# Dummy matmuls on TensorE placed at two slots of a hand-written order, and four taken out, in a conv-attention, causal-attention and expert block kernel

## The chip, the cores and the metric

The kernel runs on the 8 cores of one Trainium2 chip. The cores don't talk to each other: each has 2 of the 16 images. The time is that of the slowest core, in device microseconds, and includes what lies around the first and the last instruction. Three runs of the kernel before gave 160.11, 160.43 and 160.45 us, with a median of 160.43.

## The reference

The input x is (16, 32, 32, 64) in float32, that is 16 images of 1024 tokens with 64 channels. What is computed, per image:

```python
h = group_norm(x) * gn_scale + gn_bias          # 16 groups of 4 channels
q, k, v = h @ wq + bq, h @ wk + bk, h @ wv + bv
w = softmax(q @ k.T / 8)                        # 1024 x 1024, no mask
x = x + (w @ v) @ wo + bo
t = x.reshape(1024, 64)
u = layer_norm(t)
t = t + softmax(causal(u @ Wq.T @ (u @ Wk.T).T / 8)) @ (u @ Wv.T)
u = layer_norm(t)
probs = softmax(u @ gate_w.T + gate_b, axis=tokens)   # 32 experts
vals, idx = top_k(probs.T, 8)                   # 8 tokens per expert
pooled = sum over the 8 tokens of vals * u[idx]
out_e = gelu(pooled @ weight1 + b1) @ weight2 + b2
t = t + scatter_add(idx, vals * out_e)
```

## The kernel before

**Stages.** A core holds both of its images, n = 0 and 1. Attention is done in six phases (`PHASES`): the first layer (s = 1) of image 0 and of image 1, then the causal layer (s = 2) of each image in two halves of the tokens. A phase is a row of score units. A unit is one bank of 512 columns or less: two matmuls write `scores` (L826 with the low parts of the split operands, L828 with the high parts), ScalarE takes the exponential into `probs` (L1073), and one or two units make an item whose two values matmuls add into `values_out` (L847). In front of each layer the row maxima are needed: a "piece" is one matmul of 512 columns into one of three banks of `maxima_in` (L800), reduced by VectorE (L1391). Then `r1b` and the like turn the maxima into rows (L779 on TensorE, L1383 on VectorE), without which the second half of the scores can't start. The gate, the choice of the top 8 and the experts form a tail after the last phase.

**The order.** Each engine's program is written out along one axis of slots: at each slot come, in this order, a score unit if one starts there (every 16th slot), the values item, the pieces, and the "sides" (everything small). `SIDES`, `LATER`, `PIECE_SLOTS` and `VALUE_SLOTS` say where. TensorE executes what it has in that order, so a matmul that must wait holds up all behind it. Around slot 53 TensorE's order is:

- slot 48 the fourth score unit (unit 3) of phase 0, 49 piece 12 of image 0, 50 `p1.proj2` of image 1 (L657, L658 into `proj_ps`), 51 piece 13, 52 `w` of image 1 (L699)
- slot 53 piece 14, slot 54 piece 15, slot 55 `w` of image 0 (L699, which waits for VectorE's L1291 of image 1)
- slot 56 `p1.proj3` of image 1 (L657, L658, which waits for VectorE's low part of `p1.proj2`, L1236), slots 57 to 59 the first pieces of image 1, the first of which waits until VectorE has reduced piece 15
- slot 60 `r1b` of image 0 (L779), slot 61 a piece, slot 64 the fifth score unit (which waits for L1383)

At the end of the axis the order is: 976 the last score unit, 977 the logits of image 0's second half, 980 the last values item, 983 `f2.rs1`, 986 `f2.out1`, 989 `moe.tr0` (transposes, L764), 992 `moe.lg0` (logits, L772), 995 `moe.tr1` with 20 dummies before it, 998 `moe.lg1` with 4 dummies before it, and behind the axis `token_sums(3)` (L858), 35 dummies ("turn") and the transposes of the gates (L923), which wait for VectorE's choice of the top 8 (L1458).

**Dummy matmuls.** `keep_warm` issues matmuls of 128 columns in bf16, with a zeroed operand `warm`, into `values_out` (L854). `WARM` says how many at which point. Nobody reads what they write.

Of the kernel before, what the change touches and what calls it, by code (L numbers as in the profile page):

```python
# [31 lines left out]
B, S, C = IMAGES // CORES, 1024, 64  # L32
P = 128
# [11 lines left out]
NST, NM, NP = 2, 3, 4  # L45
# [29 lines left out]
def units_of(d):  # L75
# [3 lines left out]
    if PHASES[d][0] == 2:  # L79
# [9 lines left out]
PIECES_2 = [(c, h, w) for c in range(NT)  # L89
            for h, w in ((0, (2 * (c % NJ) + c // NJ) // 2 + 1), (1, (2 * (c % NJ) + c // NJ + 1) // 2)) if w]  # L90
# [51 lines left out]
VALUE_SLOTS = [  # L142
    [113, 146, 178, 210, 241, 243, 245, 246],
    [337, 353, 369, 385, 418, 450, 482, 500],
    [545, 577, 609, 611],
    [657, 706, 738, 740],
    [801, 817, 849, 850],
    [929, 945, 961, 980],
]
# [15 lines left out]
HIDDEN_SLOT = 1015  # L165

WARM = {
    "start": 36, "project": 23, ("f2.rs1", 1): 0, ("f2.out1", 1): 0, ("moe.tr1", 1): 20, ("moe.lg1", 1): 4,
    "turn": 35, "hidden": 0, "sums": 13,
}  # L170

ROWS_BY_VECTOR = [("r1b", 0), ("r2b", 0), ("r2b", 1), ("r1a", 1), ("r1b", 1)]

# [114 lines left out]
def done(sem, *key):  # L288

    return COUNTS[sem, key if len(key) > 1 else key[0]]  # L290
# [23 lines left out]
def build_layers(nc, ctx, x, x_t, out, by_channel, bo, gate_b, image_mask, b1_rows, b2_rows, w1, w2, shape_masks,  # L314
# [3 lines left out]
    def sb(name, shape, dt=F32):  # L318
        return ctx.enter_context(nc.sbuf_tensor(name, shape, dt))

    def ps(name, shape):
        return ctx.enter_context(nc.psum_tensor(name, shape, F32))
# [9 lines left out]
    maxima_in = ps("maxima_in", [P, NM, HALF])  # L332
    values_out = ps("values_out", [P, HALF])
# [50 lines left out]
    warm = sb("warm", [P, P], BF16)  # L384
# [75 lines left out]
    def phase_of(slot):  # L460

        for d in range(len(PHASES)):
            u, rest_of = divmod(slot - PHASE_START[d], GRAIN)
            if 0 <= u < len(UNITS[d]) and not rest_of:
                yield d, u

    def sides(engine, slot):

        for name, n in sorted(SIDES, key=SIDES.get):
            if SIDES[name, n] + LATER[engine].get((name, n), 0) == slot:  # L470
                yield name, n

    def pieces(slot):
        for (s, n), at in PIECE_SLOTS.items():
            for p, k in enumerate(at):
                if k == slot:
                    yield s, n, p

    def items(table, slot):
        for d, at in enumerate(table):  # L480
            for i, k in enumerate(at):
                if k == slot:
                    yield d, i
# [52 lines left out]
    def add_rows(eng, ops, d, i):  # L536
# [17 lines left out]
        if i == 1:  # L554

            for (lo, _), (start, _) in zip(spans, map(part_cols, ITEMS[d][0])):
                if lo > start:
                    ops.tensor_tensor(total[:, start:lo], base[:, start:lo], ones_f[:, 0:1].to_broadcast([P, lo - start]),
                                      ALU.mult)
# [57 lines left out]
    def tiles_of_bank(r):  # L617
        return slice(r * SUM_TILES, (r + 1) * SUM_TILES)

    def sums_of_tiles(r):  # L620

        return sum_banks[r].rearrange("p (t b c) -> p b t c", b=B, c=C)
# [25 lines left out]
    def _(pe):  # L648
# [133 lines left out]
        def piece(s, n, p):  # L782

            c, h, w = PIECES[s][p]
            if s == 1:

                pe.wait_ge(proj_low[n], low_count(n, 2 if h else 0))
                pe.wait_ge(proj_high[n], 4 if c >= NJ else 2)
            if s == 2:

                pe.wait_ge(proj_step, done("proj_step", "p2.tr", n, "lb"))
                pe.wait_ge(query_high, 2 * n + (2 if c >= NJ else 1))

            for v in earlier("maxima_taken", s, n, p, back=min(p + 1, NM)):
                pe.wait_ge(maxima_taken, v)
            t = 2 * (c % NJ) + c // NJ
            diagonal = s == 2 and h == t % 2
            if diagonal:
                pe.matmul(maxima_in[:, p % NM, (w - 1) * P:w * P], ident_b[:, :], mask_q[:, :], start=True, stop=True)
            pe.matmul(maxima_in[:, p % NM, 0:w * P], queries[s][n][:, c * P:(c + 1) * P],  # L800
                      keys[s][n][:, h * HALF:h * HALF + w * P], start=not diagonal, stop=True,
                      skip_group_check=diagonal).then_inc(maxima_ready, 1)

        def score(d, u):

            s, n, _ = PHASES[d]
            t, a, j0, part = UNITS[d][u]
            if u == min(v for v, unit in enumerate(UNITS[d]) if unit[1] == a):

                pe.wait_ge(fin_step, done("fin_step", f"r{s}{'ab'[a]}", n, "row"))  # L810
                pe.wait_ge(keys_copied[n], s)
                if s == 1:

                    pe.wait_ge(proj_low[n], 4)

            for v in earlier("exp_done", d, u, back=NST):
                pe.wait_ge(exp_done, v)
            width = (NJ - j0) * P
            bank = scores[:, (PHASE_START[d] // GRAIN + u) % NST, 0:width]

            masked = s == 2 and 2 * j0 + a <= t
            if masked:
                mask = mask_k[:, :] if 2 * j0 + a == t else mask_all[:, :].to_broadcast([P, P])
                pe.matmul(bank[:, 0:P], ident_b[:, :], mask, start=True, stop=True)
            columns = slice(a * HALF + j0 * P, (a + 1) * HALF)
            pe.matmul(bank, keys_hi[s][n][:, key_cols(t)], queries_lo[s][n][:, columns], start=not masked, stop=False,  # L826
                      skip_group_check=masked)
            pe.matmul(bank, keys[s][n][:, key_cols(t)], queries[s][n][:, columns], start=False, stop=True,  # L828
                      skip_group_check=masked).then_inc(scores_ready, 1)

        def values(d, i):

            s, n, _ = PHASES[d]
            v_sb = x_sb[n] if s == 1 else normed[n]
            if i == 0:

                if d:
                    pe.wait_ge(out_copied, d)
                pe.wait_ge(proj_low[1], 1)
                if s == 1:  # L840
                    pe.wait_ge(x_loaded[n], 16)
            pe.wait_ge(exp_done, max(done("exp_done", d, u) for u in item_units(d, i)))
            last = {part: max(k for k, item in enumerate(ITEMS[d]) if any(u[3] == part for u in item)) for part in (0, 1)}
            for unit in ITEMS[d][i]:
                t, _, j0, part = unit
                lo, hi = part_cols(unit)
                mm = pe.matmul(values_out[part * C:(part + 1) * C, j0 * P:HALF], v_sb[:, t, :], probs[:, i % NP, lo:hi],  # L847
                               start=i == 0, stop=i == last[part], skip_group_check=True)
            mm.then_inc(values_done, 1)

        def keep_warm(point):

            for _ in range(WARM.get(point, 0)):
                pe.matmul(values_out[:, 0:P], warm[:, :], warm[:, :], start=True, stop=True)  # L854

        def token_sums(r):
            for b in range(B):
                pe.matmul(sums_of_tiles(r)[:, b], ident_f, t2[b][:, tiles_of_bank(r), :],  # L858
                          start=b == 0, stop=False, skip_group_check=True)
# [14 lines left out]
        for p in range(PIECE_SLOTS[1, 0].count(BEFORE)):  # L874
# [3 lines left out]
            if p == 1:  # L878
# [4 lines left out]
                          stop=False)  # L883
# [3 lines left out]
                for part in (first, second):  # L887
                    mm = pe.matmul(fin_ps[part, 2 * C:3 * C], const("a_wq", first), const("a_wk", first), start=True,
                                   stop=True)
# [11 lines left out]
        for slot in range(SLOTS):  # L901
            for d, u in phase_of(slot):
                score(d, u)
            for d, i in items(VALUE_SLOTS, slot):
                values(d, i)
            for p in pieces(slot):
                piece(*p)
            for name, n in sides("pe", slot):
                if (name, n) in WARM:

                    pe.wait_ge(out_copied, len(PHASES))
                    keep_warm((name, n))
                side(name, n)


        token_sums(SUM_BANKS - 1)

        keep_warm("turn")
# [11 lines left out]
        for half in range(2):  # L930

            pe.wait_ge(gates_copied[half], 1)
            for t in range(half * NJ, (half + 1) * NJ):
                mm = pe.matmul(maxima_in[:, 2, 0:B * E], u_all[:, t, :, :].rearrange("p b c -> p (b c)"),
                               gates_t[:, t, :].rearrange("p (r x) -> p r x", r=R)[:, :, 0:B * QUADS],
                               start=t == 0, stop=t == NT - 1)
        mm.then_inc(expert_step, 1)
        token_sums(1)
        keep_warm("hidden")

        pe.wait_ge(w1_loaded, 16)
        pe.wait_ge(expert_step, done("expert_step", "e.hidden", 0, "mm") - 1)
        for k in range(PAIRS):
            for r in range(R):
                mm = pe.matmul(scores[r * GROUP_ROWS:(r + 1) * GROUP_ROWS, 0, 0:HID],  # L945
                               pooled[:, r, k * GROUP_ROWS:(k + 1) * GROUP_ROWS], w1_sb[:, k, r, :],
                               start=False, stop=k == PAIRS - 1, skip_group_check=True)
        mm.then_inc(expert_step, 1)
        token_sums(0)

        pe.wait_ge(expert_step, done("expert_step", "e.hidden", 0, "gelu"))
# [7 lines left out]
        for q in range(QUADS):  # L959
            for half in range(2):  # L960
                for r in range(R):
                    mm = pe.matmul(proj_ps[r * GROUP_ROWS:(r + 1) * GROUP_ROWS, 0:C],  # L962
                                   hidden[:, half, r, q * GROUP_ROWS:(q + 1) * GROUP_ROWS], w2_sb[:, q * R + r, half, :],
                                   start=(q, half) == (0, 0), stop=(q, half) == (QUADS - 1, 1), skip_group_check=True)
# [586 lines left out]
```

## Time and profile before

| | us |
|---|---|
| median of three runs | 160.43 |
| the profiled execution's own time | 160.32 |
| its span, first to last instruction of the slowest core (core 1) | 158.5 |
| spans of the eight cores | 155.2 to 158.5 |
| TensorE busy on core 1 | 138.9 |
| VectorE busy on core 1 | 101.2 |

So some 1.8 us of the time lie around the span of the slowest core. TensorE's "clock" in the profile is the granted share of full speed; 1.00 is 2.4 GHz and 0.50 is 1.2 GHz. A busy matmul's duration contains its latency, so that rows of matmuls overlap; the pace of a chain of matmuls is the distance between their starts.

### The profile page before, as it was taken

How to read it: one execution, taken by the hardware profiler on the slowest of the kernel's cores; microseconds unless marked ns; L12 is line 12 of the kernel's file. 1: busy time of each engine (PE TensorE's matmuls, PEld its weight loads, DVE VectorE, ACT ScalarE, POOL GpSimd, SP SyncE). 2: the span in 40 equal slices, each digit the busy share in tenths (PEclk: the TensorE clock that was granted, in tenths of full speed). 3: DMA queues.
4: the chain of work that ended last, by engine and by line, in shares of the span. 5: the costliest groups of instructions: out<-in, count | busy, mean ns of one | idle time of the engine just before them, and what ended most of it. 6: DMA issues, size and time to landing. Idle time of an engine off the chain costs nothing.

```text
span 158.5 us, 2725 instructions; the slowest of 8 cores (155.2 to 158.5 us)
## 1 busy us (share of the span) xinstructions
PE 138.9 (88%) x969; PEld 84.0 (53%) x969; DVE 101.2 (64%) x286; ACT 68.2 (43%) x134; POOL 52.6 (33%) x54
## 2 busy tenths in 40 slices
PE   7859669789999998999998888999999778869891
PEld 7747347446454273254374435754664353668691
DVE  0786996998599339854779844689546663176111
ACT  2727315444435045577345494355464213144200
POOL 6350910330543901756830500732521418000000
PEclk9977955975899999999999999999999955799999
DMA  6889970000000000000000000000000000000004
GB/s 148 198 254 281 351 267 8 0 0 0 0 0 4 0 2 0 0 0 0 0 4 0 2 0 0 6 0 4 0 0 0 0 0 6 0 0 0 4 6 132
DMA packets 3344, 6.66 MB, mean 42 GB/s; under 512 B 762, under 2 KB 2554, under 8 KB 3074
## 3 DMA queue, kind: packets, MB, share of 16 engines
q1 hardware_dynamic: 2178, 5.77, 11.8%
q10 hardware_dynamic: 1152, 0.71, 1.9%
q8 instruction: 8, 0.13, 0.3%
q14 instruction: 6, 0.05, 0.1%
HBM read 5.95 MB, written 0.52 MB: 41 GB/s over the span
## 4 chain that ended last, share of the span: by engine, by line
PE 65%; DVE 16%; ACT 11%; issue 3%; ACTq 1%; POOL 1%; DVEq 0%; POOLq 0%
PE values_out L847 15%; PE scores L826 9%; PE maxima_in L800 7%; DVE maxima L1391 7%; PE scores L828 6%; ACT probs L1073 4%; PE proj_ps L756 4%; PE maxima_in L772 3%; PE fin_ps L734 3%; PE values_out L854 2%; PE fin_ps L779 2%; PE fin_ps L764 2%; DVE keys L1236 1%; PE proj_ps L962 1%; PE scores L945 1%
## 5 line engine op out<-in xcount | busy, mean ns | idle before, releaser
L1073 ACT ACTIVATE probs<-scores 128x512 f32<-128x512 f32 (+3 forms) x62 | 31.2, 517 | 35.4 <-PE scores L828 32.6
L1391 DVE TENSOR_REDUCE maxima<-maxima_in 128x1 f32<-128x512 f32 (+3 forms) x62 | 34.2, 580 | 10.1 <-PE maxima_in L800 9.7
L563 POOL TENSOR_TENSOR prob_sum<-prob_sum,probs 128x1024 f32<-128x1024 f32 (+2 forms) x11 | 22.2, 2017 | 21.5 <-DVE prob_sum L563 11.2
L826 PE MATMUL scores<-queries_lo,keys_hi 72*128 72x512 f32 (+3 forms) x62 | 27.4, 442 | 1.7 <-ACT probs L1073 1.3
L800 PE MATMUL maxima_in<-keys,queries 128*128 128x512 f32 (+3 forms) x62 | 24.1, 429 | 0.9 <-DVE maxima L1391 0.6
L828 PE MATMUL scores<-queries,keys 128*128 128x512 f32 (+3 forms) x62 | 23.8, 383 | 0.0
L826 PEld LDWEIGHTS scores<-queries_lo,keys_hi 72*128 72x128 f32 x62 | 12.7, 205 | 13.7 <-ACT probs L1073 9.5
L847 PE MATMUL values_out<-probs,x_sb 128*64 128x512 f32 x64 | 17.7, 636 | 0.5 <-ACT probs L1073 0.3
L800 PEld LDWEIGHTS maxima_in<-keys,queries 128*128 128x128 f32 x62 | 12.3, 208 | 8.7 <-issue 6.4
L1152 POOL TENSOR_TENSOR ln_rstd<-ln_var,minus_half 128x4 f32<-128x4 f32 (+1 forms) x6 | 8.6, 1428 | 25.0 <-DVE ln_var L1346 18.0
L828 PEld LDWEIGHTS scores<-queries,keys 128*128 128x128 f32 x62 | 12.8, 207 | 1.1
L854 PE MATMUL values_out<-warm 128*128 128x128 bf16 x131 | 11.8, 268 | 1.0 <-DVE warm L1393 1.0
L847 PE MATMUL values_out<-probs,normed 128*64 128x512 f32 (+3 forms) x60 | 12.0, 453 | 0.5 <-ACT probs L1073 0.3
L854 PEld LDWEIGHTS values_out<-warm 128*128 128x128 bf16 x131 | 10.9, 125 | 2.6 <-issue 1.5
L1082 ACT COPY out_raw<-values_out 128x512 f32<-128x512 f32 x6 | 3.5, 586 | 9.4 <-PE values_out L847 9.4
L772 PE MATMUL maxima_in<-ut,gate_rows 64*128 64x512 f32 x8 | 5.4, 758 | 1.5 <-ACT ut L1042 1.3
L1383 DVE TENSOR_TENSOR queries_lo<-fin_ps,block_rows_sb 8x512 fp32r<-8x512 f32 x6 | 4.1, 689 | 3.9 <-PE fin_ps L779 3.8
L847 PEld LDWEIGHTS values_out<-probs,x_sb 128*64 128x64 f32 x64 | 3.4, 139 | 6.1 <-issue 3.9
L1164 POOL TENSOR_TENSOR x_bias<-x_sb,bias_full 128x512 f32<-128x512 f32 x2 | 2.5, 1268 | 11.6 <-DVE bias_full L1291 11.6
L1313 DVE STREAM_TRANSPOSE row_sum<-fin_ps 128x128 f32<-128x128 f32 (+1 forms) x6 | 2.2, 360 | 5.5 <-PE fin_ps L734 5.5
L563 DVE TENSOR_TENSOR prob_sum<-prob_sum,probs 128x1024 f32<-128x1024 f32 (+1 forms) x5 | 5.3, 1058 | 0.1
L847 PEld LDWEIGHTS values_out<-probs,normed 128*64 128x64 f32 x60 | 3.2, 134 | 4.0 <-issue 2.4
(198 smaller groups left out, 209.6 us busy)
## 6 DMA issues: line engine op xcount, KB each, us to landing
w_sb<-in_w SPq DMA_DIRECT2D x2, 2048.0 KB, 16.0
xt<-in_x_t SPq DMA_DIRECT2D x2, 256.0 KB, 4.1
x_sb<-in_x SPq DMA_DIRECT2D x2, 256.0 KB, 7.2
out<-t_all SPq DMA_DIRECT2D x5, 64.0 KB, 1.9
out<-t_all ACTq DMA_DIRECT2D x3, 64.0 KB, 1.8
channel_consts<-in_by_channel ACTq DMA_DIRECT2D x1, 176.5 KB, 7.0
masks_f<-in_shape_masks ACTq DMA_DIRECT2D x2, 64.0 KB, 5.5
masks_f<-in_shape_masks ACTq DMA_DIRECT2D x1, 128.0 KB, 7.9
```

Source lines behind the costliest of these rows:

```text
L563: ins = ops.tensor_tensor(view(total[:, :]), view(base[:, :]), view(new), ALU.add)
L734: mm = pe.matmul(fin_ps[r * 32:(r + 1) * 32, at:at + (hi - lo) // P * 32], ones_f[:, 0:32], source[:, lo:hi].rearrange("p (k q) -> p k q", ...
L756: mm = pe.matmul(proj_ps[:, j * width:(j + 1) * width], out_raw[:, j * P:(j + 1) * P], weights, start=True, stop=True)
L772: pe.matmul(maxima_in[:, a, :], gate_rows[part, n, :], ut[part, :], start=n == 0, stop=n == B - 1, skip_group_check=True).then_inc(fin_ste ...
L800: pe.matmul(maxima_in[:, p % NM, 0:w * P], queries[s][n][:, c * P:(c + 1) * P], keys[s][n][:, h * HALF:h * HALF + w * P], start=not diagon ...
L826: pe.matmul(bank, keys_hi[s][n][:, key_cols(t)], queries_lo[s][n][:, columns], start=not masked, stop=False, skip_group_check=masked)
L828: pe.matmul(bank, keys[s][n][:, key_cols(t)], queries[s][n][:, columns], start=False, stop=True, skip_group_check=masked).then_inc(scores_ ...
L847: mm = pe.matmul(values_out[part * C:(part + 1) * C, j0 * P:HALF], v_sb[:, t, :], probs[:, i % NP, lo:hi], start=i == 0, stop=i == last[pa ...
L854: pe.matmul(values_out[:, 0:P], warm[:, :], warm[:, :], start=True, stop=True)
L1073: nc.scalar.activation(probs[:, i % NP, lo:hi], scores[:, (PHASE_START[d] // GRAIN + u) % NST, 0:hi - lo], ACT.Exp, scale=SCALE).then_inc( ...
L1152: T.tensor_tensor(of_half(ln_rstd[:, :], a), of_half(ln_var[:, :], a), of_half(minus_half[:, :], a), ALU.pow).then_inc(norm_step, 1)
L1391: V.reduce_max(maxima[s][:, c, h:h + 1], maxima_in[:, p % NM, 0:w * P], AX.X).then_inc(maxima_taken, 1)
```

## The change

Four dummies in front of the last logits (`moe.lg1` of image 1) are taken out. A new table `FILL` puts 14 dummies at slot 53 and 16 at slot 1012, in each case behind everything else of the slot. By the order above, the 14 stand between pieces 14 and 15 of image 0, in the row of small work behind the fourth score unit. The 16 stand behind all sides of the axis that follow the last values item, thus behind the last logits and ahead of `token_sums(3)`. The 14 write `values_out`, and wait for `proj_low[1]` to be 1 (the low part of `p1.proj0` of image 1, after which nobody reads that bank; `p1.proj2` of image 1, three slots ahead, already waits for it to be 2); the 16 write the third bank of `maxima_in`, and wait until VectorE has reduced the last piece of the causal layer. Nothing else moves.

```diff
 WARM = {
-    "start": 36, "project": 23, ("f2.rs1", 1): 0, ("f2.out1", 1): 0, ("moe.tr1", 1): 20, ("moe.lg1", 1): 4,
+    "start": 36, "project": 23, ("f2.rs1", 1): 0, ("f2.out1", 1): 0, ("moe.tr1", 1): 20, ("moe.lg1", 1): 0,
     "turn": 35, "hidden": 0, "sums": 13,
 }
+
+FILL = {53: 14, 1012: 16}
...
+        def fill(count, slot):
+
+            early = slot < VALUE_SLOTS[0][0]
+            if early:
+                pe.wait_ge(proj_low[1], 1)
+            else:
+                pe.wait_ge(maxima_taken, done("maxima_taken", 2, B - 1, len(PIECES_2) - 1))
+            spare = values_out[:, 0:P] if early else maxima_in[:, NM - 1, 0:P]
+            for _ in range(count):
+                pe.matmul(spare, warm[:, :], warm[:, :], start=True, stop=True)
...
                 side(name, n)
+            if slot in FILL:
+                fill(FILL[slot], slot)
```

## Rows read from the trace of the kernel before

**Rows 1.** All cores: span and mean granted clock of TensorE.

```profile
core 0: 157.5 us, clock 0.924
core 1: 158.5 us, clock 0.914
...
core 7: 157.9 us, clock 0.968
```

**Rows 2.** Windows, core 1: stretch, length, busy PE, PEld, DVE, ACT, POOL, PEclk, DMA.

```profile
27.50:34.00 6.50, 4.99 (x21) 2.79 (x19) 6.30 (x14) 3.48 (x5) 1.90 (x2) 1.00 0.00 0
34.00:34.50 0.50, 0.44 (x3) 0.20 (x1) 0.38 (x2) 0.02 (x1) 0.50 (x1) 0.57 0.00 0
34.50:40.50 6.00, 6.00 (x13) 3.49 (x15) 4.90 (x7) 2.39 (x4) 0.96 (x2) 0.50 0.00 0
...
41.00:120.00 79.00, 75.47 (x460) 39.33 (x460) 54.19 (x162) 39.85 (x82) 32.03 (x23) 1.00 0.00 1
...
136.50:158.00 21.50, 16.16 (x276) 13.32 (x274) 7.30 (x23) 6.02 (x11) 0.00 (x0) 1.00 0.09 26
```

**Rows 3.** Chain that ended last, core 1, 26 to 46 us: start, us, what.

```profile
35.84 0.43 PE scores L828
...
41.73 0.24 PE scores L826
```

**Rows 4.** Timeline, TensorE, core 1: start, us, what, xcount, [idle before <- releaser].

```profile
29.60 0.81 PE L800 MATMUL maxima_in<-keys,queries 128*128 128x512 f32 x2
30.34 0.43 PE L699 MATMUL fin_ps<-w_out,affine 64*128 64x64 f32 x2
31.66 0.47 PE L657 MATMUL proj_ps<-x_stack,qk_lo 128*128 128x512 f32 x1 [0.89 <-DVE keys L1236]
...
32.98 0.94 PE L800 MATMUL maxima_in<-keys,queries 128*128 128x512 f32 x3 [0.62 <-DVE maxima L1391]
```

**Rows 5.** Timeline, TensorE and the last ScalarE copy of core 3.

```profile
31.95 0.47 PE L657 MATMUL proj_ps<-x_stack,qk_lo 128*128 128x512 f32 x1 [0.90 <-DVE keys L1236]
...
33.27 0.93 PE L800 MATMUL maxima_in<-keys,queries 128*128 128x512 f32 x3 [0.63 <-DVE maxima L1391]
...
123.22 0.59 ACT L1082 COPY out_raw<-values_out 128x512 f32<-128x512 f32 x1 [1.44 <-PE values_out L847]
```

**Rows 6.** Windows, core 3, the stretch that is low on core 1.

```profile
34.50:40.50 6.00, 5.69 (x22) 3.32 (x22) 5.87 (x9) 2.62 (x5) 1.77 (x2) 1.00 0.00 0
```

**Rows 7.** Timeline, TensorE and the last ScalarE copy of core 7.

```profile
33.43 0.47 PE L657 MATMUL proj_ps<-x_stack,qk_lo 128*128 128x512 f32 x1 [0.90 <-DVE keys L1236]
...
124.75 0.59 ACT L1082 COPY out_raw<-values_out 128x512 f32<-128x512 f32 x1 [1.45 <-PE values_out L847]
```

**Rows 8.** Timeline of core 1: last copy of values, and the tail.

```profile
125.43 0.59 ACT L1082 COPY out_raw<-values_out 128x512 f32<-128x512 f32 x1 [1.44 <-PE values_out L847]
...
131.75 2.04 PE L772 MATMUL maxima_in<-ut,gate_rows 64*128 64x512 f32 x2 [0.76 <-ACT ut L1042]
...
133.72 2.31 PE L854 MATMUL values_out<-warm 128*128 128x128 bf16 x20
...
136.59 0.39 PE L854 MATMUL values_out<-warm 128*128 128x128 bf16 x4
...
137.51 1.09 PE L772 MATMUL maxima_in<-ut,gate_rows 64*128 64x512 f32 x2 [0.54 <-ACT ut L1042]
...
139.08 2.12 PE L854 MATMUL values_out<-warm 128*128 128x128 bf16 x35
...
142.51 1.26 PE L923 MATMUL maxima_in<-masks_f,prob_sum 128*128 128x128 f32 x8 [1.31 <-DVE prob_sum L1458]
...
152.53 0.90 PE L854 MATMUL values_out<-warm 128*128 128x128 bf16 x13
```

**Rows 9.** Timeline, VectorE of core 1, around slot 53.

```profile
30.76 0.76 DVE L1236 SCALAR_TENSOR_TENSOR keys<-proj_ps,bias_qk,keys 64x512 fp32r<-64x512 f32 x1
31.55 1.29 DVE L1391 TENSOR_REDUCE maxima<-maxima_in 128x1 f32<-128x512 f32 x2
```

## The prediction

> **What bounds the kernel now.** I read the cores first, because the time is that of the slowest of them. Core 1 is the slowest with a span of 158.5 us, core 7 is next with 157.9 [rows 1]. So whatever is repaired on core 1 alone is worth 158.5 - 157.9 = 0.6 us at most: after that core 7 sets the time.
>
> Then the granted clock by stretches. On core 1 TensorE has the full clock from 27.5 to 34, half of it (1.2 GHz) from 34.5 to 40.5, the full clock again from 41 to 120, and once more from 136.5 to the end [rows 2]. It is busy for 75.47 of the 79 us between 41 and 120 [rows 2], so it is TensorE that sets the pace there, and time lost ahead of it isn't won back.
>
> Then the chain of waits through the low stretch. There a matmul of 512 columns takes 0.43 us, and 0.24 behind it [rows 3]. What is that worth in all? I take two points that every core passes: the start of `p1.proj3` (L657) and the last copy of the values (L1082). On core 1 they lie 125.43 - 31.66 = 93.77 us apart [rows 4, 8], on core 3 123.22 - 31.95 = 91.27 [rows 5], on core 7 124.75 - 33.43 = 91.32 [rows 7]. Core 3 holds the full clock where core 1 is low [rows 6]. The low stretch costs core 1 93.77 - 91.3 = 2.5 us.
>
> What did TensorE do before its clock fell at about 34? In the timeline it stood idle for 0.89 us until VectorE's L1236 was done, and then for 0.62 until a reduction was [rows 4]. But core 3 has the same two waits, 0.90 and 0.63, at the same places [rows 5], and kept its clock [rows 6]. So these waits don't suffice for the fall, which hits a core by chance. That they are a part of its cause is what I assume from here on, not what a row shows.
>
> **The first place: 14 dummies between pieces 14 and 15.** Price of one: 35 of them lie in 2.12 us and 13 in 0.90, both at the full clock, so one costs (2.12 - 0.90) / 22 = 0.055 us [rows 8], and 14 cost 0.78. At half clock 20 lie in 2.31, or 0.116 each [rows 8], and 14 would cost 1.62. The clock is full from 27.5 to 34 [rows 2], so I take 0.78.
>
> What lies behind them? The pair of pieces 14 and 15 starts at 29.60 [rows 4]; at 0.24 for a matmul of this width [rows 3] the dummies start at 29.84 and end at 30.6, and piece 15 is done at 31.0. VectorE reduces the pair from 31.55 to 32.84, thus its second half from about 32.2 [rows 9]: 1.2 us of slack. `w` of image 0 follows at some 30.9 and not at 30.34, takes 0.43 [rows 4] and ends at 31.3; VectorE comes to its result behind that pair, at 32.84 or later: slack of 1.5. `p1.proj3` is released by L1236, which ends at 30.76 + 0.76 = 31.52 whatever TensorE does [rows 9], so it starts at 31.66 as before. The 0.78 us are thus hidden by the 0.89 idle ahead of `p1.proj3` and by 0.2 ahead of `w`, 1.1 in all; without that cover they would delay all that follows by 0.78. The added wait on `proj_low[1]` is for a value that TensorE has waited for at slot 50. Cost: nothing at the full clock; 1.62 - 1.1 = 0.5 at the low one.
>
> What they bring: the idle time ahead of `p1.proj3` shrinks from 0.89 to some 0.3 us; that of 0.62 stays. Bounds of the gain: nothing, if the clock falls nonetheless, and the whole 2.5 us on core 1, if it doesn't. As core 3 holds the clock with the waits as they are, core 1 is nearer to holding it than to falling by much, and I take the upper bound for it. For the kernel that is 0.6 us, since core 7 is left as it is.
>
> A rule speaks against this place. The Trainium skill, "TensorE: Matmul & The Clock Gate", section "LDWEIGHTS (loading the stationary operand)", puts a weight load at its columns over 1.2 GHz. By it a dummy with its own load of 128 columns would take an estimated 107 ns even at the full clock, 14 of them 1.5 us, more than the idle time there, and `p1.proj3` would be 0.4 us late. The rows don't agree: at the full clock it is 0.055 us from one dummy to the next, weight loads included [rows 8].
>
> **The four taken out.** They start at 136.59 and last 0.39; the last logits start at 137.51, after 0.54 us in which TensorE waits for ScalarE's copy of `ut` [rows 8]. The copy is what hides the four, so that nothing is won by taking them out. The clock is full from 136.5 on [rows 2], before the four begin, so it isn't they who raised it on core 1. Cost and gain nothing; a loss is possible on a core where the clock would rise later (a rival below).
>
> **The second place: 16 behind the last logits.** 16 x 0.055 = 0.89 us at the full clock. Behind them are `token_sums(3)` and the 35 dummies, which end at 139.08 + 2.12 = 141.2 and now at 142.1. The gates' transposes wait for VectorE until 142.51, with 1.31 us of idle time ahead of them [rows 8]; 0.4 are left. The wait for VectorE's last piece is for something that the first logits of the image have waited for. Cost nothing; with the low clock, 16 x 0.116 = 1.85 us against 1.31. To bring something they would have to prevent a fall of the clock behind 136.5, and core 1 has none [rows 2]. So nothing again.
>
> **Sum.** The profiled execution took 160.32 us, which is 158.5 of span and 1.8 around it. First place -0.6, the four 0, second place 0: 159.7. The 160.32 lie 0.11 below the median of the runs, so that against the median the forecast is 159.8 us.
>
> **Rivals.**
>
> *The clock falls nonetheless, or another core is the slowest one.* For it: the 14 end at 30.6 and the clock falls at about 34, behind a wait of 0.62 that stays [rows 2, 4]; and the three runs shown lie within 0.34 us, closer together than a chance event of 2.5 us on one of eight cores should leave them. Against it: in the profiled execution the slowest core is just the one with the low stretch. Time: 160.4.
>
> *Slower: the clock in the tail rises later without the four.* Its place is between the 20 dummies and the last logits. Where the clock would have risen just behind the four, it now may stay low. Then the last logits take 2.04 us and not 1.09 (the first pair and the second [rows 8]), 0.95 us on the chain to the top 8, and the 16 behind them add up to 1.85 - 1.31 = 0.5. Against it: on core 1 the clock rose ahead of the four. It decides the time from a core whose span was over 157.6 (157.6 + 0.95 = 158.5). On core 7: 157.9 + 0.95 + 1.8 = 160.7, up to 161.2.
>
> *More than 0.6.* The low stretch may hit any core, and the order in which the cores come can be another one. If core 7 were as early as core 0 (157.5 [rows 1]), 159.3 would be left, and less if both were early.
>
> *The dummies' clock is their own affair:* they run in idle time and change nothing. That is the first rival's number.
>
> **How the numbers follow.** Forecast case (159.4 to 160.1): 0.52. Clock or slowest core unmoved (160.1 to 160.7): 0.26. Tail clock late (160.7 and above): 0.12. More than 0.6 (158.8 to 159.4): 0.10. A measurement of this kernel can tell about 0.2%, or 0.3 us, from no change. Faster by more than that is below 160.1: the forecast case and most of the last one, less what of the former ends at its edge, 0.58. Within it is most of the second case, 0.27 with that edge. Slower: 0.15. The range leaves out the upper part of the tail case and the lowest part of the last one: 159.1 to 160.8.
>
> **What would show it.** In the profile after: the full clock on every core between 28 and 120; L657 of `p1.proj3` still released by L1236, with some 0.3 us of idle time ahead of it; 91.3 us from there to the last L1082 on every core; the last logits at 1.09 us; 0.4 us of idle time ahead of the gates' transposes and not 1.31; a slowest core at 157.9. Wrong would be: a low stretch near 34 on some core; `p1.proj3` released by TensorE's own queue; L923 late by its own queue; logits of 2 us at the end of a slow core.

## The result and the profile after

Over 20 runs each, the changed kernel takes 159.64 us and the kernel before 160.35. The ratio is 0.9952, with a 95% interval of 0.9932 to 0.9973: faster by 0.5%, or 0.77 us. The forecast was 159.8. The ratio is taken without the four slow executions of the changed kernel (161.36 to 161.71 us); the medians of all 20 runs alone would give 0.9956.

The profiled execution of the changed kernel is one in which a single core came late (161.68 us, span 159.8); in 4 of its 20 runs one core or two came late by as much. The other seven cores show the usual course. Its spans, the counterpart of [rows 1]:

```profile
core 0: 154.0 us, clock 0.945
core 1: 156.8 us, clock 0.924
...
core 4: 157.1 us, clock 0.913
...
core 7: 159.8 us, clock 0.947
```

Without core 7 the slowest core would be at 157.1. The lines of the listing have moved: L657 is now L659, L800 is L802, L923 is L938, L1236 is L1251, L1391 is L1406, L1082 is L1097, the other dummies (L854) are L856, and the new dummies are L867.

**The first place.** TensorE of core 7, the counterpart of [rows 4, 7] (start, us, what, count, idle time before it and its releaser):

```profile
31.57 0.95 PE L867 MATMUL values_out<-warm 128*128 128x128 bf16 x14
32.33 0.48 PE L802 MATMUL maxima_in<-keys,queries 128*128 128x512 f32 x1
32.74 0.43 PE L701 MATMUL fin_ps<-w_out,affine 64*128 64x64 f32 x2
33.29 0.47 PE L659 MATMUL proj_ps<-x_stack,qk_lo 128*128 128x512 f32 x1
...
34.61 0.92 PE L802 MATMUL maxima_in<-keys,queries 128*128 128x512 f32 x3 [0.62 <-DVE maxima L1406]
...
124.62 0.59 ACT L1097 COPY out_raw<-values_out 128x512 f32<-128x512 f32 x1 [1.45 <-PE values_out L849]
```

The wait of 0.9 us ahead of `p1.proj3` is gone, the one of 0.62 behind it is as it was. From L659 to the copy lie 124.62 - 33.29 = 91.33 us, and 91.28 to 91.33 on all eight cores, where core 1 of before had 93.77 [rows 4, 8]. No core has a low clock between 28 and 120. The lines for core 7 follow (stretch, length, busy time of TensorE, its weight loads, VectorE, ScalarE and GpSimd, the granted clock, DMA share and GB/s):

```profile
28.00:41.00 13.00, 11.29 (x54) 6.37 (x52) 12.61 (x24) 6.09 (x10) 3.05 (x3) 1.00 0.00 0
41.00:120.00 79.00, 75.50 (x462) 39.12 (x461) 54.96 (x163) 39.98 (x82) 32.88 (x23) 1.00 0.00 1
...
136.50:143.00 6.50, 6.50 (x43) 4.93 (x43) 3.77 (x10) 1.93 (x3) 0.00 (x0) 0.50 0.00 0
```

The last line is what made core 7 late: the clock is still at half in 136.5 to 143, where core 1 of before had the full one [rows 2].

**The tail.** First core 1, whose course is the usual one, the counterpart of [rows 8]:

```profile
135.80 1.09 PE L774 MATMUL maxima_in<-ut,gate_rows 64*128 64x512 f32 x2 [0.76 <-ACT ut L1057]
136.82 1.07 PE L867 MATMUL maxima_in<-warm 128*128 128x128 bf16 x16
137.73 0.66 PE L871 MATMUL fin_ps<-t_all,masks_f 128*128 128x128 f32 x4
138.23 2.12 PE L856 MATMUL values_out<-warm 128*128 128x128 bf16 x35
140.80 1.26 PE L938 MATMUL maxima_in<-masks_f,prob_sum 128*128 128x128 f32 x8 [0.46 <-DVE prob_sum L1473]
```

The 16 have taken the idle time ahead of the gates' transposes from 1.31 to 0.46 us, and the transposes are still released by VectorE. Then core 7:

```profile
134.43 1.06 PE L766 MATMUL fin_ps<-masks_f,u_all 128*64 128x128 f32 x4
136.24 2.04 PE L774 MATMUL maxima_in<-ut,gate_rows 64*128 64x512 f32 x2 [0.76 <-ACT ut L1057]
138.22 1.89 PE L867 MATMUL maxima_in<-warm 128*128 128x128 bf16 x16
139.90 1.16 PE L871 MATMUL fin_ps<-t_all,masks_f 128*128 128x128 f32 x4
140.86 3.24 PE L856 MATMUL values_out<-warm 128*128 128x128 bf16 x35
143.94 1.04 PE L938 MATMUL maxima_in<-masks_f,prob_sum 128*128 128x128 f32 x8
```

The logits take 2.04 us, the 16 take 1.89, the 35 take 3.24, and the transposes wait for nobody but TensorE's own queue. They start 19.3 us behind the copy of the values (143.94 - 124.62), on core 1 17.0 (140.80 - 123.77).

### The profile page after: what moved, and what is told of

Same layout as the page of the kernel before. It is cut to its first block, busy times and chain, and to the rows that moved or that the text cites. A ratio compares the mean times of both kernels' runs of the same rounds, so it can differ in the third digit from the quotient of the medians.

```text
span 159.8 us, 2778 instructions; the slowest of 8 cores (154.0 to 159.8 us)
## 1 busy us (share of the span) xinstructions
PE 143.4 (90%) x995; PEld 87.3 (55%) x995; DVE 100.7 (63%) x286; ACT 68.1 (43%) x134; POOL 52.6 (33%) x54
## 4 chain that ended last, share of the span: by engine, by line
PE 68%; DVE 14%; ACT 9%; issue 3%; DMA 2%; POOL 1%; ACTq 0%; DVEq 0%; POOLq 0%
PE values_out L849 15%; PE scores L828 8%; PE maxima_in L802 7%; DVE maxima L1406 6%; PE scores L830 6%; ACT probs L1088 4%; PE maxima_in L774 4%; PE values_out L856 4%; PE proj_ps L758 4%; PE fin_ps L736 2%; DMA xt<-in_x_t 2%; PE fin_ps L766 2%; PE fin_ps L781 2%; DVE qk_lo L1286 1%; PE proj_ps L977 1%
## 5 line engine op out<-in xcount | busy, mean ns | idle before, releaser
L1088 ACT ACTIVATE probs<-scores 128x512 f32<-128x512 f32 (+3 forms) x62 | 31.1, 517 | 32.2 <-PE scores L830 29.3
L1406 DVE TENSOR_REDUCE maxima<-maxima_in 128x1 f32<-128x512 f32 (+3 forms) x62 | 34.2, 580 | 9.5 <-PE maxima_in L802 9.1
L828 PE MATMUL scores<-queries_lo,keys_hi 72*128 72x512 f32 (+3 forms) x62 | 26.2, 422 | 1.9 <-ACT probs L1088 1.3
L802 PE MATMUL maxima_in<-keys,queries 128*128 128x512 f32 (+3 forms) x62 | 24.8, 442 | 1.4 <-DVE maxima L1406 1.3
L830 PE MATMUL scores<-queries,keys 128*128 128x512 f32 (+3 forms) x62 | 22.6, 364 | 0.0
L828 PEld LDWEIGHTS scores<-queries_lo,keys_hi 72*128 72x128 f32 x62 | 12.1, 195 | 14.1 <-ACT probs L1088 10.1
L849 PE MATMUL values_out<-probs,x_sb 128*64 128x512 f32 x64 | 17.0, 615 | 0.5 <-ACT probs L1088 0.3
L802 PEld LDWEIGHTS maxima_in<-keys,queries 128*128 128x128 f32 x62 | 12.4, 212 | 8.5 <-issue 6.4
L856 PE MATMUL values_out<-warm 128*128 128x128 bf16 x127 | 13.1, 293 | 1.0 <-DVE warm L1408 1.0
L856 PEld LDWEIGHTS values_out<-warm 128*128 128x128 bf16 x127 | 12.3, 139 | 2.6 <-issue 1.5
L830 PEld LDWEIGHTS scores<-queries,keys 128*128 128x128 f32 x62 | 12.1, 195 | 0.8
L774 PE MATMUL maxima_in<-ut,gate_rows 64*128 64x512 f32 x8 | 6.3, 882 | 1.7 <-ACT ut L1057 1.5
L1097 ACT COPY out_raw<-values_out 128x512 f32<-128x512 f32 x6 | 3.5, 586 | 9.4 <-PE values_out L849 9.4
L1374 DVE MAX8 top_halves<-logits 128x8 f32<-128x512 f32 x2 | 1.4, 695 | 6.6 <-ACT logits L994 6.6
```

Source lines behind the costliest of these rows:

```text
L774: pe.matmul(maxima_in[:, a, :], gate_rows[part, n, :], ut[part, :], start=n == 0, stop=n == B - 1, skip_group_check=True).then_inc(fin_ste ...
L1088: nc.scalar.activation(probs[:, i % NP, lo:hi], scores[:, (PHASE_START[d] // GRAIN + u) % NST, 0:hi - lo], ACT.Exp, scale=SCALE).then_inc( ...
L1406: V.reduce_max(maxima[s][:, c, h:h + 1], maxima_in[:, p % NM, 0:w * P], AX.X).then_inc(maxima_taken, 1)
```

## Experiments

Theory A is that of the prediction; by B the gain has another source, by C the missing four cost something, by D the 16 are a part of the gain. All edits are to the changed kernel. Each kernel was timed in 6 to 13 runs beside the kernel before on the same chip. "Spans" are those of every core in every run; three executions far from all others (170.42 and 172.09 us of the kernel before, 171.85 of the one with the four put back) are left out of the counts of spans.

**The kernel before once more**, for its spans.

> The kernel before, unchanged, run once more so that the spans of all eight cores are there for every execution, which they are not in the profile of before alone. Both theories: ratio 1.000. Theory A (the 14 dummies at the first place keep the clock up near 34 us): some cores of some executions lie 2.5 us above the others, at any core, and the profile shows a low stretch near 34 on one core or none. Theory B (the gain came from somewhere else): no such cores.

Ratio 0.9997 (0.9962 to 1.0031). In the profiled execution two cores have the low stretch, core 0 and core 5. This is core 0, the stretches around its `p1.proj3`, and `p1.proj3` itself:

```profile
20.00:26.70 6.70, 5.67 (x14) 4.16 (x15) 5.13 (x12) 2.46 (x4) 0.28 (x2) 0.50 0.33 119
26.90:33.50 6.60, 5.09 (x20) 2.94 (x18) 6.40 (x15) 3.19 (x5) 1.61 (x2) 1.00 0.00 0
33.70:40.40 6.70, 6.64 (x16) 3.73 (x17) 5.36 (x8) 2.51 (x5) 1.49 (x2) 0.50 0.00 0
...
31.45 0.47 PE L657 MATMUL proj_ps<-x_stack,qk_lo 128*128 128x512 f32 x1 [0.88 <-DVE keys L1236]
```

Core 5 is the slowest of that execution with 159.2. Over all runs of the kernel before that were made beside these experiments, 123 of 800 spans are at or over 158.5, and 74 of 100 executions have such a core. That is a stand-in for the fall near 34 and not the same thing: two of the four cores on which a trace shows the fall have spans of 158.2 and 158.3, and one of 158.8 has none. Counted in the traces, it is on 4 of 32 cores of the four kernels that have no dummies at the first place (before, this one, and below the second place alone and the four out alone). So the fall isn't rare: it hits about one core in seven or eight, and most executions have a core that it hit. Theory B has fallen. The closeness of the first three runs (0.34 us) was no evidence against it; 20 runs of the kernel before go from 158.84 to 162.64.

Nor is it blind chance which core falls. The start of the kernel has low stretches of its own, and what differs is when the clock rose from the last of them. On this core it rose at 26.8, 4.65 us ahead of `p1.proj3`. On all four cores that fell it rose 4.4 to 4.7 us ahead; on the 28 that kept the clock it had risen earlier than that (6.7 to 7.0 us ahead, 22 cores) or later (4.0 to 4.3, six cores). On some cores the record of the early clock starts only at this rise.

**Each part alone.**

First place alone:

```diff
-    ("moe.lg1", 1): 0,
+    ("moe.lg1", 1): 4,
-FILL = {53: 14, 1012: 16}
+FILL = {53: 14}
```

Second place alone, the four out:

```diff
-FILL = {53: 14, 1012: 16}
+FILL = {1012: 16}
```

The four out, nothing added:

```diff
-FILL = {53: 14, 1012: 16}
+FILL = {}
```

> Only the 14 dummies at slot 53; the four ahead of the last logits are kept and the 16 are left out. Theory A (the first place is the whole gain): as fast as the full change, ratio 0.995. Theory C (the 14 gain and the loss of the four costs): faster than the full change, 0.990 to 0.994, and no core whose tail stays at half clock until 143. Theory D (the 16 are a part of the gain): slower than the full change, 0.998.

> Only the second place: 16 dummies behind the last logits, the four ahead of them out, no 14 at slot 53. Theory A: ratio 1.000, and on a core with the full clock 0.4 us of idle time ahead of the gates' transposes. Theory C: 1.00 to 1.01, with single cores 2 us late in the tail. Theory D: 0.997.

> Only the four dummies ahead of the last logits are out; nothing is added at either place. Theory A: ratio 1.000. Theory C (without the four the clock rises later on some cores): 1.000 to 1.01, single cores with the last logits at 2.0 us and not 1.1, and a span 1 to 2 us longer.

| | median us | ratio | 95% interval | spans at or over 158.5 |
|---|---|---|---|---|
| first place alone | 159.64 | 0.9940 | 0.9923 to 0.9957 | 0 of 96 |
| second place alone, four out | 160.33 | 0.9992 | 0.9975 to 1.0008 | 15 of 96 |
| four out alone | 160.62 | 0.9996 | 0.9957 to 1.0034 | 15 of 96 |

The first place is the whole gain, 0.6%, and it takes away the spans at or over 158.5. The traces show the same with like set against like. In the kernels with the 14 at slot 53, these and those below, eleven cores had their clock rise 4.4 to 4.7 us ahead of `p1.proj3`, as the four cores that fell; none of the eleven fell. This is one of them, core 0 of the full change, whose clock rose 4.6 us ahead:

```profile
19.40:26.10 6.70, 5.78 (x14) 4.21 (x15) 5.13 (x11) 2.57 (x4) 0.16 (x1) 0.50 0.56 202
26.20:33.00 6.80, 6.06 (x35) 3.78 (x34) 6.60 (x15) 3.39 (x5) 1.83 (x2) 1.00 0.00 0
33.00:42.00 9.00, 8.69 (x34) 4.66 (x34) 8.81 (x13) 4.01 (x8) 3.12 (x2) 1.00 0.00 0
...
30.75 0.47 PE L659 MATMUL proj_ps<-x_stack,qk_lo 128*128 128x512 f32 x1
```

 The second place and the missing four move nothing that a median shows. Theory D has fallen. Theory C isn't decided by these.

**The four put back into the full change.**

```diff
-    ("moe.lg1", 1): 0,
+    ("moe.lg1", 1): 4,
```

> The full change (14 at slot 53, 16 behind the last logits) with the four dummies ahead of the last logits put back. In the profile of the full change one core of eight held half clock in the tail until 143.2 us and ended 2.1 us later than its start alone explains; 5 of its 160 spans were at or over 159.3. Theory C (the four missing ones let this happen): ratio 0.993 to 0.995 and none of 96 spans at or over 159.3. Theory A (they don't matter): ratio 0.995 and such spans as often as before, 1 to 3 of 96.

159.45 us, ratio 0.9944 (0.9921 to 0.9967), and 0 of 80 spans at or over 159.3; the full change had 5 of 160. In the whole study no kernel with the 14 and at least four dummies ahead of the last logits had one, in 544 spans (the two kernels with a filled tail below included). These counts alone don't convict the missing four: the kernel before, which has them, has 22 of 800 spans at or over 159.3, 15 of them at 160.5 to 160.9, and no trace of such an execution was taken. More telling is a pair of cores. In the changed kernel's core 7 the clock fell 1.52 us behind the copy of the values and rose 18.59 behind it. In the profile of the first place alone, with the four kept, core 5 has the fall at 1.51, and the rise at 11.75. This is its TensorE:

```profile
133.87 1.06 PE L766 MATMUL fin_ps<-masks_f,u_all 128*64 128x128 f32 x4
134.73 0.63 PE L856 MATMUL values_out<-warm 128*128 128x128 bf16 x4
135.69 1.15 PE L774 MATMUL maxima_in<-ut,gate_rows 64*128 64x512 f32 x2 [0.33 <-ACT ut L1057]
...
137.31 2.12 PE L856 MATMUL values_out<-warm 128*128 128x128 bf16 x35
140.75 1.25 PE L938 MATMUL maxima_in<-masks_f,prob_sum 128*128 128x128 f32 x8 [1.32 <-DVE prob_sum L1473]
```

Up to the transposes (L766) it does what core 7 does, at the same distances; then come the four, and the logits run at the full clock. From the copy to the end it takes 32.7 us, core 7 35.2. That is one core against one. In the three other profiles with twenty and no four (the two above and the next one below) the clock was back by 11.3 us behind the copy on all 24 cores, but on none of them had it fallen 1.5 us behind it.

**The four out, first place kept; and ten dummies in the place of the twenty.**

Both kernels have the first edit, the kernel with ten also the second.

```diff
-FILL = {53: 14, 1012: 16}
+FILL = {53: 14}
```

```diff
-    ("moe.tr1", 1): 20,
+    ("moe.tr1", 1): 10,
```

> The 14 at slot 53, the four ahead of the last logits out, no 16: the full change without its second place. Theory C (the four are what lets the clock rise in time on cores where it falls about 1.5 us behind the last copy of the values): as the full change, some of the spans at or over 159.3 (about 3 in 96), ratio 0.995. Theory A (they don't matter): none beyond what the first place alone had (0 of 96), 0.994.

> As the one before, with 10 dummies in the place of the 20 behind the first of the last two logits. Theory C (dummies between the two transposes are what brings the clock back): the clock rises 3.4 us or more later on many cores, their last logits take 2.04 us, and the time is 1 to 3 us longer, 1.00 to 1.01. Theory A: no change against the first place alone, 0.994, as TensorE waits there anyway.

With the four out: 159.52 us, ratio 0.9941 (0.9903 to 0.9978), 2 of 96 spans at 158.5 and 158.6 and none at 159.3. That is between the theories, and as no profiled core fell at 1.5 us, it hardly tests theory C. With ten for twenty: 160.09, ratio 0.9981 (0.9948 to 1.0013). Here the clock rose 16.8 to 18.0 us behind the copy on seven of eight cores, where it came by 11.8 in every profile with twenty and four and nothing ahead of them in the tail. Core 0:

```profile
131.84 1.06 PE L766 MATMUL fin_ps<-masks_f,u_all 128*64 128x128 f32 x4
133.66 2.04 PE L774 MATMUL maxima_in<-ut,gate_rows 64*128 64x512 f32 x2 [0.76 <-ACT ut L1057]
135.63 1.22 PE L871 MATMUL fin_ps<-t_all,masks_f 128*128 128x128 f32 x4
136.64 3.92 PE L856 MATMUL values_out<-warm 128*128 128x128 bf16 x35
140.37 1.06 PE L938 MATMUL maxima_in<-masks_f,prob_sum 128*128 128x128 f32 x8
```

So it is shown that dummies between the two pairs of logits bring the clock back: with twenty and no four it was back by 11.3 us behind the copy on 31 of 32 cores, with ten on none of eight. The price is smaller than theory C had it: the transposes start 17.8 us behind the copy (140.37 - 122.53), 0.8 later than on an undisturbed core. Core 7 of the full change had 2.3. Of the difference of 1.5 us, 0.5 is there before the logits start (11.6 against 11.1 us behind the copy), the 16 at half clock add 1.7 (138.22 to 139.90), and 0.7 comes off again, as the 35 take 3.24 us and not 3.92. Here the late rise is due to the missing ten. That on core 7 it was due to the missing four rests on the pair of cores above; the 16 make it dear.

**How much cover there is at the first place.**

Twice the dummies at the same slot, or the same number behind `p1.proj3`; in both the four are kept and there are no 16.

```diff
-FILL = {53: 14, 1012: 16}
+FILL = {53: 28}
```

```diff
-FILL = {53: 14, 1012: 16}
+FILL = {56: 14}
```

> 28 dummies at slot 53 and not 14, four kept, no 16. By the sum 28 x 0.055 = 1.54 us stand against 1.1 us of idle time. Theory A: no low stretch near 34, and p1.proj3 0.4 to 0.5 us late and released by TensorE's own queue, so 0.997 (0.994 + 0.003). Rival (what is late there is won back by the waits behind it): 0.994.

> 14 dummies at slot 56, behind p1.proj3 of image 1, in the second of the two waits (0.62 us); none at slot 53; four kept, no 16. Theory A, as far as it says that the idle time itself brings the clock down: no low stretch near 34 and 0.994, since 14 x 0.055 = 0.78 us just fill the time until the first piece of image 1. Rival (only the time ahead of p1.proj3 counts, or the matmuls that the 14 pushed later): cores at or over 158.5 as often as before, 1.000.

28 dummies: 159.26 us, ratio 0.9944 (0.9921 to 0.9967), no span at or over 158.5. Core 6:

```profile
31.54 1.74 PE L867 MATMUL values_out<-warm 128*128 128x128 bf16 x28
33.08 0.47 PE L802 MATMUL maxima_in<-keys,queries 128*128 128x512 f32 x1
33.49 0.43 PE L701 MATMUL fin_ps<-w_out,affine 64*128 64x64 f32 x2
33.85 0.50 PE L659 MATMUL proj_ps<-x_stack,qk_lo 128*128 128x512 f32 x1
...
34.58 0.94 PE L802 MATMUL maxima_in<-keys,queries 128*128 128x512 f32 x3
```

`p1.proj3` is late now, as the sum said: L1251 had ended at 33.12 and it starts at 33.85, 0.73 us later, where 0.14 is usual (31.52 to 31.66 [rows 4, 9]). But the pieces behind it, at 34.58, start 2.22 us behind the start of L1251 (32.36), just as before (32.98 - 30.76 [rows 4, 9]). The next wait takes up what is late. From `p1.proj3` to the last copy it is 90.7 us on every core and not 91.3. The rival is right, and the cover is 1.1 + 0.6 us.

14 behind `p1.proj3`: 159.48 us, ratio 0.9937 (0.9910 to 0.9964), no span at or over 158.5. Core 6, where the first wait is back and the second is gone:

```profile
33.42 0.47 PE L659 MATMUL proj_ps<-x_stack,qk_lo 128*128 128x512 f32 x1 [0.89 <-DVE keys L1251]
33.73 0.40 PE L660 MATMUL proj_ps<-x_stack,qk_hi 128*128 128x512 f32 x1
33.97 0.95 PE L867 MATMUL values_out<-warm 128*128 128x128 bf16 x14
34.74 0.94 PE L802 MATMUL maxima_in<-keys,queries 128*128 128x512 f32 x3
```

So either wait may be filled, and with one of the two filled no fall was seen. For the second wait that rests on the spans (0 of 96, where 15% were the rule), as none of its eight profiled cores had its clock rise 4.4 to 4.7 us ahead. What the prediction assumed, that the waits are a part of the cause, is confirmed so far. Whether it is the idle time or the work put into it that counts wasn't separated: every dummy added there both shortens idle time and adds work, and no run has one without the other.

**More in the tail.** Twelve dummies for the four:

```diff
-    ("moe.lg1", 1): 0,
+    ("moe.lg1", 1): 12,
-FILL = {53: 14, 1012: 16}
+FILL = {53: 14}
```

> The 14 at slot 53, 12 dummies in the place of the four ahead of the last logits, no 16. 12 take 0.66 us at the full clock and 1.4 at half, and TensorE waits there for 0.76 or so without them. Theory A: like the first place alone, 0.994. Theory C: no late tail, and the tail of the cores with a late rise is shorter, ratio 0.991 to 0.993. Against both: where the clock is still low, the last logits are 0.6 us late, 0.997.

159.58 us, ratio 0.9951 (0.9934 to 0.9968), no span at or over 158.5: nothing gained or lost beyond four that a median shows. The next two fill the waits at the beginning of the tail, where the clock falls. Slot 980 is directly behind the last values item. The first has 4 ahead of the last logits and the new `FILL`; the second, shown here, has dummies at two more points.

```diff
-    ("moe.lg1", 1): 0,
+    ("moe.lg1", 1): 4, ("moe.tr0", 1): 14, ("moe.lg0", 1): 8,
-FILL = {53: 14, 1012: 16}
+FILL = {53: 14, 980: 12}
```

> The 14 at slot 53, four kept, and 12 dummies at slot 980, directly behind the last values item, where TensorE waits 0.7 to 0.9 us for the copy of the values. In the profiles so far the tail behind that copy takes 33.1 us where the clock falls 0.7 to 1.1 us behind it, and 32.0 where it falls at 3.0 to 3.7. Theory E (the 12 keep the clock up over the first of these falls): most cores fall at 3 and later and have the tail of 32.0, ratio 0.988 (0.994 less 1.0 us). Rival: the wait is too small a part of what makes the clock fall, 0.994.

> As the one before, with 14 more dummies ahead of the transposes of the first half and 8 ahead of its logits. Theory E: no fall in the tail on most cores; the first pair of logits at 1.1 us and not 2.04, the tail 31 us or less, ratio 0.98 to 0.985. Rival: where the clock falls nonetheless, 14 at 0.116 us are 1.6 us against a wait of 1.0, and the time is 0.6 us longer than without them, 0.998.

| | runs | median us | ratio | 95% interval | from the copy to the end, us |
|---|---|---|---|---|---|
| 12 at slot 980 | 6 | 158.42 | 0.9862 | 0.9799 to 0.9925 | 29.3 to 32.5 |
| and 14, 8 in the waits behind | 6 | 156.05 | 0.9727 | 0.9684 to 0.9770 | 29.2 to 29.4 |

With the 12 alone the clock of four of eight cores doesn't fall as long as TensorE has work, and they end 29.3 to 29.5 us behind the copy; the other four fall 4.3 to 5.3 us behind it and take 30.8 to 32.5. Theory E had the size (0.988) but not the course, as it had most cores fall at 3 us and later. With all three, none of eight falls before TensorE's last matmul. Core 7 of that kernel:

```profile
123.82 0.84 PE L867 MATMUL maxima_in<-warm 128*128 128x128 bf16 x12
124.60 0.65 PE L736 MATMUL fin_ps<-prob_sum,ones_f 128*32 128x128 f32 x16
...
126.11 0.94 PE L856 MATMUL values_out<-warm 128*128 128x128 bf16 x14
127.25 0.63 PE L766 MATMUL fin_ps<-masks_f,u_all 128*64 128x128 f32 x4 [0.20 <-DVE t_all L1348]
127.72 0.61 PE L856 MATMUL values_out<-warm 128*128 128x128 bf16 x8
128.64 1.09 PE L774 MATMUL maxima_in<-ut,gate_rows 64*128 64x512 f32 x2 [0.31 <-ACT ut L1057]
```

The first pair of logits takes 1.09 us, where [rows 8] have 2.04, and the transposes (L766) and logits (L774) of the first half are still released by another engine. The row sums (L736) follow the 12 without a wait, but start 0.66 us behind the copy's start (123.94), as against 0.64 on core 7 of the changed kernel, which has no dummies there. So the dummies cost next to nothing. The tail is 33.1 - 29.3 = 3.8 us shorter than on core 1 of before. The gain of 2.7% was underestimated (0.98 to 0.985 expected): the expectation counted 2 us for a fall avoided, and it is almost 4. This version beats both kernels: 156.05 us, over six runs on one chip.

## Why the prediction was right, and where it wasn't

- **Core 7 bounds the gain from core 1.** Right in size: 0.6 us forecast, 0.77 measured for the change, and 0.96 for the first place alone (0.6% of 160.5). The low stretch costs a core 2.5 us, but the kernel only what lies between that core and the next. That one execution gave the right number is in part luck: 157.9 as the span of the next core was read once, and it is what most executions have. In ten of the 16 executions behind the ratio, the slowest core of the changed kernel had 157.7 to 157.9.
- **The fall hits a core by chance.** Only half right. It comes on one core in seven or eight, and 74 of 100 executions have a core at or over 158.5, so the tightness of the three runs was no support for the first rival. And the waits alone don't decide: the four cores that fell are those whose clock had risen 4.4 to 4.7 us ahead of `p1.proj3`. "Core 1 is nearer to holding it than to falling by much" had nothing behind it but the one comparison with core 3, whose clock had risen 4.1 us ahead.
- **The idle time is a part of the cause.** Assumed, and shown as far as this: dummies in either of the two waits do away with the fall.
- **14 dummies at 0.055 us, hidden.** Right: 35 last 2.12 us and 14 last 0.95, which is (2.12 - 0.95) / 21 = 0.056. `p1.proj3` had 0.1 us of idle time left ahead of it and not 0.3, as the dummies and piece 15 came 0.1 and `w` 0.2 later than worked out. The cover was understated by the wait of 0.6 behind it. The estimate of 107 ns, worked out from the rule of the Trainium skill for a weight load ("TensorE: Matmul & The Clock Gate", section "LDWEIGHTS (loading the stationary operand)") doesn't hold for these dummies at the full clock.
- **The four out, nothing.** Right for the median (0.9996, 0.9957 to 1.0034). As a statement about every core it failed: "it wasn't they who raised it on core 1" held for that core and for most, not, by the pair of cores, for one whose clock falls 1.5 us behind the copy.
- **The 16, nothing.** Right where the clock is full: 0.4 us of idle time forecast, 0.46 measured. They bring nothing either. Where it is low, the transposes came late by TensorE's own queue, one of the signs of being wrong.
- **The slower rival** came true on the one late core that was profiled, with two of the signs of being wrong (logits of 2 us, L923 behind its own queue). The other four spans of the 5 of 160 at or over 159.3 are alike in size (159.6 to 159.9, runs of 161.4 to 161.7), but weren't profiled. Mechanism and place were right, the range (160.7 to 161.2) too low. The term that was mis-sized is the 16, priced at 0.5 us beyond their cover; I had left out that `token_sums(3)` and the 35 are slow too at that clock (1.16 and 3.24 us for 0.66 and 2.12), which uses up the cover first. With that the transposes are 2.3 us late and not 1.45.

What stays open: how often the late rise comes with and without the four. With the four out and no 16, in 96 spans it wasn't seen at its full price. The kernel before has its four, and 15 of 800 spans at 160.5 to 160.9; an estimate, 158.7 for a core with the fall near 34 and the 2.1 us that the late rise cost core 7 (35.2 - 33.1), gives 160.8, so they may be the same thing on top of that fall. If so, the four don't always prevent it.

## What to carry to other kernels

Where single cores are slower by a fixed amount, compare the distance between two points that all cores pass, and read the granted clock in between; the spans of all cores over all runs tell how often it comes. If one core in eight is hit, most executions have such a core, and their median already holds the loss. Compare the cores that fell with those that didn't by when the clock last rose. A dummy in a wait costs nothing as long as the wait is released by another engine and the clock is full; its price at half clock counts everything that stands behind it in the same queue. Here the places worth filling were the waits ahead of a fall of the clock; 12 dummies for four behind its rise gave nothing.

## What the runs showed of the hardware

What I had not expected is how short the waits are behind which the clock falls: 0.89 and 0.62 us, with work in between. It fell on 4 of 32 profiled cores, each time on those where it had risen 4.4 to 4.7 us ahead of `p1.proj3`, and on none of the eleven with such a rise once the 14 stood at slot 53. With the 14 in the second wait 0 of 96 spans are at or over 158.5, without any 15 of 96. A rise can come late too: with 10 dummies for 20 between the two pairs of logits, core 0 is at half clock (1.2 GHz) over both of these stretches:

```profile
124.00:133.00 9.00, 7.16 (x32) 4.40 (x28) 4.32 (x20) 2.10 (x5) 4.00 (x4) 0.50 0.01 3
133.00:140.00 7.00, 6.34 (x38) 4.81 (x39) 3.36 (x7) 2.44 (x4) 0.00 (x0) 0.50 0.00 0
```
